# Last query block's products in two passes of 256 queries, with the last tiles' work rearranged around them

## The edit

The products of block 3 run in two passes: queries 0 to 255 in slots 96 to 111, queries 256 to 511 in slots 112 to 127, with matmuls of 256 columns, 32 for each chunk and pass (512 in place of 256). Tiles 8 to 13 go through V, T and F beside them, one every five slots; tiles 12 and 13 need only the first pass. F of tile 13 comes after the last product of slot 127. Block 3's row sums are closed at slot 106 and no longer after the products. Tiles 14 and 15 remain behind, as V, V, T, F, T, F. Tiles 12 to 15 have row buffers of their own in the space of `PT[0]`, loaded once block 2's products have been formed. For tiles 14 and 15 the chain is shared between engines: VectorE forms the residual and the statistics (`front`), ScalarE subtracts the mean (`centre`, with the sign turned), VectorE reduces and forms the scale (`back`), GpSimd scales and rounds, ScalarE takes the rounding constant off and writes `aq` (`rounded`). These two tiles also have transposed buffers of their own in `OT[0]`, so that `evict_aT` need not wait for the F of the tile before.

```diff
-VO_SLOT = {(t // 4 + 1) * 32 + 8 * (t % 4) + 1: t for t in range(NQ - 4)}
-RS_SLOT = {k + 3: t for k, t in VO_SLOT.items()}
-AT_SLOT = {k + 7: t for k, t in VO_SLOT.items()}
-FF_SLOT = {k + 11: t for k, t in VO_SLOT.items()}
+VO_SLOT = {(t // 4 + 1) * 32 + 8 * (t % 4) + 1: t for t in range(8)}
+VO_SLOT.update({97 + 5 * (t - 8): t for t in range(8, 14)})
+RS_SLOT = {k + (3 if t < 8 else 2): t for k, t in VO_SLOT.items()}
+AT_SLOT = {k + (7 if t < 8 else 4): t for k, t in VO_SLOT.items()}
+FF_SLOT = {k + (11 if t < 8 else 6): t for k, t in VO_SLOT.items() if t < 13}
+FF_SLOT[127] = 13
...
-TAIL = [("T", 11), ("F", 11), ("V", 12), ("V", 13), ("T", 12), ("V", 14), ("F", 12), ("T", 13), ("F", 13),
-        ("V", 15), ("T", 14), ("F", 14), ("T", 15), ("F", 15)]
+TL = NQ - 4
+TC = NQ - 2
+TAIL = [("V", 14), ("V", 15), ("T", 14), ("F", 14), ("T", 15), ("F", 15)]
...
+        PT0f = PT[0][:].bitcast(F32)
+        hxt = [PT0f[:, 1024 * r:1024 * (r + 1)] for r in range(4)]
+        hnt = [PT0f[:, 1024 * r:1024 * (r + 1)] for r in range(4, 6)]
+        aTt = [OT[0][:, 1024 * r:1024 * (r + 1)] for r in range(2)]
...
             for t in range(NQ):
+                if t == 8:
+                    e.wait_ge(t_pv, 3 * DC)
+                    e.wait_ge(t_sum, 3)
+                    for r in range(4):
+                        e.dma_start(out=hxt[r], in_=xb[128 * (TL + r):128 * (TL + r + 1), :]).then_inc(d_t[r], 16)
                 e.wait_ge(v_out, 2 * t + 2)
-                e.dma_start(out=y[128 * t:128 * (t + 1), :], in_=hx[t % 2][:]).then_inc(d_o[t % 2], 16)
-                if t + 2 < NQ:
+                e.dma_start(out=y[128 * t:128 * (t + 1), :], in_=hx_of(t)).then_inc(d_o[t % 2], 16)
+                if t + 2 < TL:
                     load(t + 2)
...
+            for t in range(TC, NQ):                                   # GpSimd
+                h = hnt[t - TC]
+                e.wait_ge(v_sc, t - TC + 1)
+                e.tensor_scalar(out=h, in0=h, scalar1=tst[:, 8 * t + 6:8 * t + 7], scalar2=MAGIC,
+                                op0=OP.mult, op1=OP.add).then_inc(g_round, 1)
...
+            def front(t):                                             # VectorE
...
+                for eh in range(2):
+                    c = slice(512 * eh, 512 * eh + 512)
+                    e.scalar_tensor_tensor(out=h[:, c], in0=pb[b + eh][:], scalar=rinv[:, t:t + 1],
+                                           in1=h[:, c], op0=OP.mult, op1=OP.add).then_inc(v_hop, 1)
+                for eh in range(2):
+                    e.wait_ge(v_hop, 2 * t + eh + 1)
+                    own(e.bn_stats(out=tst6[:, q + 6 * eh:q + 6 * eh + 6], in_=h[:, 512 * eh:512 * eh + 512]))
+                settle()
+                e.bn_aggr(out=s[:, 0:2], in_=tst6[:, q:q + 12]).then_inc(v_mv2, 1)
+            def back(t):
+                s = tst[:, 8 * t:8 * t + 8]
+                e.wait_ge(a_hn, t - TC + 1)
+                own(e.tensor_reduce(out=s[:, 2:3], in_=hnt[t - TC], axis=AX, op=OP.max, apply_absolute_value=True))
...
-            row_inv(NB - 1)
-            out_rows(11)
-            chain(12)
-            chain(13)
-            out_rows(12)
-            chain(14)
+            front(14)
             out_rows(13)
-            chain(15)
+            front(15)
+            back(14)
+            back(15)
+            settle()
             out_rows(14)
             out_rows(15)
...
+            def rounded(t):                                           # ScalarE
+                e.wait_ge(g_round, t - TC + 1)
+                e.wait_ge(t_aT, t - 1)
+                e.activation(out=aq[t % 2][:], in_=hnt[t - TC], func=AF.Copy, bias=-MAGIC).then_inc(a_aq, 1)
+            def centre(t):
+                e.wait_ge(v_mv2, t + 1)
+                e.activation(out=hnt[t - TC], in_=hxt[t - TL], func=AF.Identity, bias=tst[:, 8 * t:8 * t + 1],
+                             scale=-1.0).then_inc(a_hn, 1)
...
-            evict_aT(11)
-            rstd2(12)
-            rstd2(13)
-            evict_aT(12)
+            centre(14)
             rstd2(14)
-            evict_aT(13)
+            centre(15)
             rstd2(15)
+            rounded(14)
             evict_aT(14)
+            rounded(15)
             evict_aT(15)
...
+            def pv_half(half, c, kb):                                 # TensorE
+                if kb == 0:
+                    e.wait_ge(a_ot, DC * (NB - 1 + half) + c - 1)
+                if half == 0 and c < 1:
+                    e.wait_ge(a_exp, NT * (NB - 1) + kb + 1)
+                at = 512 * kb + 256 * half
+                last = e.matmul(pb[c % 2][:, 0:256], xn[:, 1024 * kb + 128 * c:1024 * kb + 128 * c + 128],
+                                PT[1][:, at:at + 256], start=(kb == 0), stop=(kb == NT - 1))
+                if kb == NT - 1:
+                    last.then_inc(t_pv, 1)
...
-                    for kb in range(8):
+                    if n == NB - 1:
+                        for kb in range(16 * (slot % 2), 16 * (slot % 2) + 16):
+                            pv_half(slot // 16, slot % 16 // 2, kb)
+                    for kb in range(8 if n < NB - 1 else 0):
                         pv(n, slot // 4, 8 * (slot % 4) + kb)
...
+                    if k == LAST - 22:
+                        sum_rows(NB - 1)
```

More of the change, by code:

```diff
@@ L74 @@
 WQ_SLOT = {16 + 2 * j: j for j in range(DC)}
-TAIL = [("T", 11), ("F", 11), ("V", 12), ("V", 13), ("T", 12), ("V", 14), ("F", 12), ("T", 13), ("F", 13),
-        ("V", 15), ("T", 14), ("F", 14), ("T", 15), ("F", 15)]
-PAIRS = [(k, "V", t, 4) for k, t in VO_SLOT.items()] + [(k, "F", t, 4) for k, t in FF_SLOT.items() if k < LAST]
+TL = NQ - 4
+TC = NQ - 2
+TAIL = [("V", 14), ("V", 15), ("T", 14), ("F", 14), ("T", 15), ("F", 15)]
+PAIRS = [(k, "V", t, 4) for k, t in VO_SLOT.items()] + [(k, "F", t, 4 if t < 7 else 2) for k, t in FF_SLOT.items()]
 PAIRS = [x[1:] for x in sorted(PAIRS)]
-PAIRS += [("F", 11, 4), ("V", 12, 2), ("V", 13, 0), ("V", 14, 4), ("F", 12, 2), ("F", 13, 0), ("V", 15, 2),
-          ("F", 14, 4), ("F", 15, 0)]
+PAIRS += [("V", 14, 4), ("V", 15, 0), ("F", 14, 2), ("F", 15, 4)]
 PAIR_OF = {(kind, t): b for kind, t, b in PAIRS}
@@ L145, in build_nc, with hx_of, aT_of @@
         xnT = [PT[0][:, 8192 + 4096 * p:8192 + 4096 * (p + 1)] for p in range(2)]
+        PT0f = PT[0][:].bitcast(F32)
+        hxt = [PT0f[:, 1024 * r:1024 * (r + 1)] for r in range(4)]
+        hnt = [PT0f[:, 1024 * r:1024 * (r + 1)] for r in range(4, 6)]
+        aTt = [OT[0][:, 1024 * r:1024 * (r + 1)] for r in range(2)]
+        def hx_of(t):
+            return hx[t % 2][:] if t < TL else hxt[t - TL]
+        def aT_of(t):
+            return aqT[:] if t < TC else aTt[t - TC]
         pb = [es.enter_context(nc.psum_tensor(f"pb{k}", [128, 512], F32)) for k in range(8)]
@@ L154, in build_nc @@
         d_o = [sem(f"d_o{p}") for p in range(2)]
+        d_t = [sem(f"d_t{r}") for r in range(4)]
+        a_hn, v_sc, g_round, a_aq = sem("a_hn"), sem("v_sc"), sem("g_round"), sem("a_aq")
         g_init, g_scaled, g_clip, g_xn = sem("g_init"), sem("g_scaled"), sem("g_clip"), sem("g_xn")
@@ L318, in chain @@
                 b = PAIR_OF["V", t]
+                h = hx_of(t)
                 e.wait_ge(t_vo, t + 1)
-                e.wait_ge(d_r[p], 16 * (t // 2 + 1))
+                if t < TL:
+                    e.wait_ge(d_r[p], 16 * (t // 2 + 1))
+                else:
+                    e.wait_ge(d_t[t - TL], 16)
                 e.wait_ge(v_rinv, t // 4 + 1)
@@ L323, in chain @@
                     c = slice(512 * eh, 512 * eh + 512)
-                    e.scalar_tensor_tensor(out=hx[p][:, c], in0=pb[b + eh][:], scalar=rinv[:, t:t + 1],
-                                           in1=hx[p][:, c], op0=OP.mult, op1=OP.add).then_inc(v_hop, 1)
+                    e.scalar_tensor_tensor(out=h[:, c], in0=pb[b + eh][:], scalar=rinv[:, t:t + 1],
+                                           in1=h[:, c], op0=OP.mult, op1=OP.add).then_inc(v_hop, 1)
                 for eh in range(2):
@@ L328, in chain @@
                     own(e.bn_stats(out=tst6[:, 12 * p + 6 * eh:12 * p + 6 * eh + 6],
-                                   in_=hx[p][:, 512 * eh:512 * eh + 512]))
+                                   in_=h[:, 512 * eh:512 * eh + 512]))
                 settle()
@@ L332, in chain @@
                 e.wait_ge(v_mv2, t + 1)
-                own(e.tensor_scalar(out=hn[:], in0=hx[p][:], scalar1=s[:, 0:1], scalar2=None, op0=OP.subtract))
+                own(e.tensor_scalar(out=hn[:], in0=h, scalar1=s[:, 0:1], scalar2=None, op0=OP.subtract))
                 settle()
@@ L353, in chain @@
                                 op0=OP.subtract).then_inc(v_aq, 1)
+            def front(t):
+                s = tst[:, 8 * t:8 * t + 8]
+                b = PAIR_OF["V", t]
+                h = hxt[t - TL]
+                q = 12 * (t % 2)
+                e.wait_ge(t_vo, t + 1)
+                e.wait_ge(d_t[t - TL], 16)
```

(74 more changed lines are left out.)

## The computation

```python
def layernorm(x):                       # no weights, eps 1e-5
    return (x - mean(x)) / sqrt(var(x) + 1e-5)

def attn(x, Q, K, VO):                  # Q, K: 64 x 1024; VO: 1024 x 1024
    scores = (x @ Q.T) @ (x @ K.T).T / sqrt(1024)
    return softmax(scores) @ (x @ VO)

def ffn(x, weight):
    w_scale = mean(abs(weight)) + 1e-8
    w_quant = clip(round(weight / w_scale), -1, 1)
    a_scale = max(abs(x), axis=-1) + 1e-8
    a_quant = round(clip(x / a_scale * 127, -128, 127))
    return a_quant @ w_quant.T * (w_scale * a_scale / 127)

x = x + attn(layernorm(x), Q, K, VO)
x = x + ffn(layernorm(x), weight)
```

## Where the time went without the edit

| | before |
| --- | --- |
| time, median of 3 runs | 547.15 us (546.27 to 547.4) |
| time of the profiled execution | 546.35 us |
| its span, slowest of 8 cores (core 4) | 544.8 us |
| spans of the 8 cores | 540.0 to 544.8 us |
| busy: TensorE matmul (PE) | 461.5 us (85%) |
| busy: VectorE (DVE) | 268.5 us (49%) |
| busy: ScalarE (ACT) | 192.4 us (35%) |
| busy: GpSimd (POOL) | 85.6 us (16%) |
| the core's mean granted TensorE clock | 0.942 of full |

### Its profile

One profiled execution on the slowest core, in us unless ns is written; L12 is line 12 of the kernel. 1 busy time (PEld: TensorE's weight loads), 2 busy tenths in 40 slices (PEclk: granted clock), 3 DMA queues, 4 the chain that ended last, 5 costly groups with the idle time before them and its releaser, 6 DMA issues.

```text
span 544.8 us, 7756 instructions; the slowest of 8 cores (540.0 to 544.8 us)
## 1 busy us (share of the span) xinstructions
PE 461.5 (85%) x2373; PEld 218.0 (40%) x2418; DVE 268.5 (49%) x508; ACT 192.4 (35%) x325; POOL 85.6 (16%) x46
## 2 busy tenths in 40 slices
PE   0376765998999999999999999999999999865535
PEld 0344432343444444444445444444544444422212
DVE  2878965476877614326144332614326145174542
ACT  0689992567255623331332233233110111101110
POOL 5997890000570000000000000000000000000000
PEclk9978888799999999999999999999999999888568
DMA  8986669500000000020210102021020220221021
GB/s 208 332 265 233 239 211 209 103 0 1 2 1 1 1 1 1 1 78 0 78 50 29 68 12 78 1 77 67 13 78 1 77 78 1 77 77 66 13 78 77
DMA packets 11590, 40.60 MB, mean 75 GB/s; under 512 B 1184, under 2 KB 1184, under 8 KB 11552
## 3 DMA queue, kind: packets, MB, share of 16 engines
q1 hardware_dynamic: 10368, 37.75, 20.3%
q0 software_dynamic: 1184, 2.36, 2.9%
HBM read 34.08 MB, written 8.39 MB: 78 GB/s over the span
## 4 chain that ended last, share of the span: by engine, by line
PE 79%; issue 6%; ACT 6%; DMA 4%; DVE 4%; SPq 0%; DVEq 0%; ACTq 0%
PE pb L569 40%; PE pb L633 11%; PE pb L612 9%; PE pb L561 5%; PE pb L542 4%; ACT PT L422 3%; PE pb L533 2%; DMA PT<-xb 2%; PE pb L524 2%; PE pb L583 1%; PE pb L622 1%; DMA hx<-xb 1%; DMA y<-hx 1%; DVE pmax L256 1%; ACT aqT L484 1%
## 5 line engine op out<-in xcount | busy, mean ns | idle before, releaser
L569 PE MATMUL pb<-PT,xn 128*128 128x512 bf16 x997 | 248.6, 380 | 3.2 <-DVE xqT L272 0.9
L569 PEld LDWEIGHTS pb<-PT,xn 128*128 128x128 bf16 x1024 | 99.5, 98 | 121.9 <-issue 11.0
L454 ACT ACTIVATE PT<-pb 128x512 bf16<-128x512 f32 x128 | 74.3, 598 | 143.2 <-PE pb L561 143.2
L256 DVE TENSOR_REDUCE pmax<-pb 128x1 f32<-128x512 f32 x128 | 85.5, 688 | 31.6 <-PE pb L542 31.5
L324 DVE SCALAR_TENSOR_TENSOR hx<-pb,rinv,hx 128x512 f32<-128x512 f32 x32 | 22.5, 746 | 130.1 <-PE pb L612 117.7
L633 PE MATMUL pb<-wq,aqT 128*128 128x512 bf16 x246 | 62.9, 409 | 24.9 <-ACT aqT L484 24.2
L612 PE MATMUL pb<-VOc,OT 128*128 128x512 bf16 x253 | 58.8, 385 | 0.3 <-issue 0.2
L461 ACT CAST OT<-pb 128x512 bf16<-128x512 f32 x32 | 18.7, 586 | 104.1 <-PE pb L569 104.1
L524 PE MATMUL pb<-ident,xn 128*128 128x128 bf16 x256 | 23.6, 250 | 36.2 <-ACT xn L414 18.8
L542 PE MATMUL pb<-xkT,xqT 66*128 66x512 bf16 x128 | 49.5, 391 | 1.8 <-ACT xqT L429 1.0
L213 POOL TENSOR_SCALAR xn<-PT,mv,rstd 128x1024 bf16<-128x1024 f32 x13 | 49.1, 3780 | 9.3 <-ACT rstd L410 9.3
(11 more groups left out here) (63 smaller groups left out, 265.0 us busy)
## 6 DMA issues: line engine op xcount, KB each, us to landing
PT<-xb SPq DMA_DIRECT2D x26, 512.0 KB, 6.4
hx<-xb SPq DMA_DIRECT2D x22, 512.0 KB, 3.3
y<-hx SPq DMA_DIRECT2D x16, 512.0 KB, 2.6
PT<-wt SPq DMA_DIRECT2D x8, 512.0 KB, 4.9
VOc<-vo POOLq DMA_DIRECT2D x1, 2048.0 KB, 23.4
KQT<-kq POOLq DMA_DIRECT2D x1, 256.0 KB, 9.7
```

Of the source, the lines that this page charges most:

```text
L256: e.reduce_max(out=pmax[:, NG * t + j:NG * t + j + 1], in_=pb[S1_BANK[s]][:], axis=AX).then_inc(v_s1, 1)
L454: e.activation(out=PT[n % 2][:, 512 * kb:512 * kb + 512], in_=pb[2 + kb % 2][:], func=AF.Exp).then_inc(a_exp, 1)
L569: last = e.matmul(pb[c % 2][:], xn[:, 1024 * kb + 128 * c:1024 * kb + 128 * c + 128], PT[n % 2][:, 512 * kb:512 * kb + 512], start=(kb == ...
```

## Expected

TensorE was taken as busy at full clock up to 468 us, then the last tiles wait for one another for 76.7 us. Products ending at 486.3 plus 37.8 give 524.1 us span; with 1.5 outside, about 525.6; predicted 525.5, 519 to 533.

## Measured

Run time went down by 3.5%.

| | before | after |
| --- | --- | --- |
| time, median | 547.15 us (546.27 to 547.4, 3 runs) | 528.06 us (527.38 to 528.5, 4 runs) |
| ratio to before, 95% interval | | 0.9652 (0.9634 to 0.9669) |
| time of the profiled execution | 546.35 us | 527.38 us |
| its span, slowest core | 544.8 us | 524.7 us (core 7) |
| busy: TensorE, VectorE | 461.5, 268.5 us | 459.9, 263.2 us |

What follows compares the result with a forecast made beforehand.

Steps and rivals of the forecast that it cites:

- 16.7 us of TensorE's work move beside the products, and narrow matmuls cost 1.5 us: Block 3's products: work of tiles 12, 13 and the end of 11 moves in, so products end near 486.3 us.
- 37.8 us from the last product to the end: Tail behind the products: tiles 14 and 15 finish with no load in it, about 37.8 us.
- the clock term: Tail: F of tile 14 takes 6 us after idle time at a low clock, F of tile 15 4.5.
- the way through GpSimd, ScalarE and the transposes: Tail, before F of tile 14: GpSimd's step 1.1 us, two ScalarE passes and the transposes about 3.3.
- The prediction's case against itself: Block 3's matmuls: 256 columns don't hide 98 ns weight loads; 512 add 50 us, 575 in all; slower given 0.05.
- the time outside the span of the slowest core: Between the span and the kernel's time: 1.5 us, added to the 524.1 us span.

## Afterwards

### Why the prediction was right

**The outcome and its cause.** About 525.5 us was forecast, 519 to 533, and 528.06 us was measured (547.15 before, ratio 0.9652, 0.9634 to 0.9669). The cause is the stretch behind the last product. It shrank from 76.5 to 37.35 us (medians of the eight cores), because fewer tiles are left there and no store and load stand between them, while the products took only 18.25 us longer. Two parts of the change do this, and each was measured by itself. With the two passes alone the kernel took 534.4 us (12.2 us less than before), with own buffers and early loads alone 536.1 us (10.6 less), with both but without the shared chains 524.7 us (22.0 less). The third part, the sharing of the last two chains between engines, took about 3 us of that back.

**The step "16.7 us of TensorE's work move beside the products, and narrow matmuls cost 1.5 us" was right in its sum, 18.2 us, in part by luck.** Measured were 18.25 us (from the place where block 3's sums end, the same in both kernels, to the last product). But the work itself took about 16.1 us (four products of 3.45 us, three sets of transposes of 0.45 to 0.61, row sums of 0.8), and the narrow matmuls cost about 0.8 us (109 ns for 256 columns beside 216 for 512). A wait that the prediction did not have made up for it: in the kernel before TensorE had no wait above 0.2 us in this stretch, now transposes (L725) stood waiting for the last step of VectorE's chain (L386), 1.3 us in the median of the cores. On the slowest core it was 2.2 us, for tiles 9, 10, 11 and 12 (in total, times, longest; 395 to 486 us), and the stretch took 91.5 us there in place of 90.5:

```profile
PE pb L725 <- DVE aq L386: 2.2, 4, 1.0
```

The rows of tiles 9 to 11 still come behind a store into the same buffer, and the chain of tile 9 shows how late:

```profile
401.58 3.45 DMA y<-hx
405.09 5.23 DMA hx<-xb
```

The first of the four early loads was issued 0.5 us after this load, and it took 5.2 us (3.7 to 5.3 on the eight cores); the same load with the passes alone, where no others follow, took 3.2 to 3.9. The early loads did collide with a load that was wanted sooner, at the price of a wait of 0.35 us for TensorE there. The longest wait, 1.0 us for tile 11, hangs on a store and a load too; the other two, 0.41 us each, come from ScalarE, where the tile's scale factor stood behind the eviction of a product. The stores are slower as well: 2.6 to 2.7 us each in this stretch of the kernel before, 2.8 to 5.1 in the kernel after, and no faster with the passes alone. Why was not tried.

**The step "37.8 us from the last product to the end" was right:** 37.35 us in the median, 36.7 on the slowest core. On that core the clock term in it was too high by about 1.6 us: F of tile 14 was put at 6 us after the idle time and took 5.27 (5.1 to 5.9 on the eight cores), F of tile 15 at 4.5 and took 3.63. Part of that was made up by the way through GpSimd, ScalarE and the transposes, put at 4.4 us, which took 5.0. The granted clock shows which F paid. The columns are the stretch in us, its length, the busy us of matmuls, weight loads, VectorE, ScalarE and GpSimd, the granted clock as a share of full speed, the DMA share and GB/s:

```profile
500.00:505.00 5.00, 0.00 (x0) 0.00 (x0) 4.51 (x11) 1.54 (x3) 0.57 (x1) 0.76 0.26 105
505.00:510.00 5.00, 1.58 (x10) 1.06 (x11) 1.12 (x5) 2.89 (x3) 1.67 (x2) 0.50 0.00 0
510.00:515.00 5.00, 5.00 (x24) 2.11 (x21) 0.19 (x1) 0.14 (x1) 0.00 (x0) 0.72 0.00 0
```

TensorE did nothing from 498.4 to 507.0 us and was then granted 0.50, which is the lower of its two levels (1.2 of 2.4 GHz); the 16 matmuls of tile 14's F took 5.27 us in place of 3.45.

**What the prediction did not see.** It summed the shared chains as they stood and never asked whether they pay. With the chains of tiles 14 and 15 put back on VectorE alone, the kernel took 524.7 us in place of 528.1. Sharing took the tile from engine to engine at 1.15 us (ScalarE) and 1.12 us (GpSimd) for passes that VectorE does in 0.75 us each. Above all, the back half of tile 14's chain (its maximum and scale) was put behind the stored rows of 13 and the front of 15, so that the transposes of tile 14 started 11.9 us after the start of its chain; on VectorE alone it was 8.1 us. With the sharing kept and only this order undone it was 9.2 us and the kernel took 526.4 us. Nor did it ask whether the old arrangement had a cheaper fault. With early loads, work left where it was and two evictions on ScalarE put ahead of another tile's scale factor, the kernel took 529.2 us, which can't be told from the 528.1 of the whole change by its interval (0.9653 to 0.971 against 0.9634 to 0.9669), though in the profiled executions the products and the stretch behind them together took 2.4 us more. Moving the work was thus one of two ways to about the same time, not the only one.

**The prediction's case against itself,** weight loads of 98 ns standing in the open at half the width, did not come about: 512 loads with a mean of 98 ns are recorded, and the matmuls still follow each other in 109 ns.

**What remained of the difference** of 2.5 us between 525.5 and 528.06: the span was forecast as 524.1 and was 524.7 us; the time outside the span of the slowest core was taken as 1.5 us from before (546.35 less 544.8) and was 2.7 us in the profiled execution (527.38 less 524.7); and that execution was 0.7 us below the median. Why the part outside the span grew was not tried.

### What to carry to other kernels

Where the last tiles of a pipeline stand in a row behind the main work, measure the stretch from the last piece of main work to the end and follow its chain of waits. A store into the same buffer and the load behind it cost 5.9 us together here, twice over, and an eviction that stood in an engine's queue behind another tile's wait some 7 us; to mend both took buffers and a few lines, and reached about the time of the whole change before any work was moved. Splitting a chain over more engines paid nothing here, because one tile's way through it got longer: 11.9 us in place of 8.1, of which 2.7 us came from interleaving two tiles on the engine that both need, and the end came about 3 us later.

### What the runs showed of the hardware

Halving the moving width from 512 to 256 columns, with a weight load of 98 ns for each matmul, was nearly free on TensorE at a granted clock of 1.00: 109 ns beside 216. And a long wait of TensorE was paid twice: with early loads alone, F of tile 13 behind 5.8 us of waiting for its eviction began at a granted clock of 0.50 and took 6.30 us; with that eviction put first it came after 1.4 us of waiting, at 1.00, and took 3.61 us. The wait just ahead does not tell it alone: in the kernel after F of tile 14 also came after 1.4 us, but TensorE had stood still for 8.65 us before that tile's transposes, and F took 5.27 us, begun at 0.50.
